# A recurrent attention block with a gated fp8-style feed-forward layer: layer-normed tokens turned by VectorE and a round trip through DRAM, and the cross terms of split products in the other order

## The edit

The tokens of groups 1 to 3 are no longer transposed by TensorE. VectorE normalises two tiles at a time (`stage_x`, four times for a group, in units of pairs 4 to 6 of the group before, or 3 to 6) and turns them in 32x32 blocks into `xres`; the SP queue stores that to DRAM and loads it back in four parts, which puts the blocks in place in `xn` (`turn_x`). ScalarE and VectorE split the turned tokens from `xn` (`split_staged_x`, `rest_staged_x`) instead of from PSUM. Since `xres` is also `finish`'s buffer, `finish` of tiles 2 and 3 moves into the next pair, ahead of the weights' `_lo` parts. Some loops over pairs are unrolled, and in the last pair output tiles 0 and 1 of the first batch are made head by head. In `product`, the second and third matmuls change places: `left_lo` x `right_hi` now comes before `left_hi` x `right_lo`. The first group's tokens are still transposed by TensorE.

```diff
+        x_staging = xres[:].rearrange("p s d -> p (s d)").rearrange("p (q t k c) -> p q t k c", q=QB, t=2, k=KT)
+
+        def staged_x(b, t):
+
+            half = xn[:, b * TT + t // 2 * 2:b * TT + t // 2 * 2 + 2, :].rearrange("p s d -> p (s d)")
+            return half.rearrange("p (a t k c) -> p t a k c", a=QB, t=2, k=KT)[:, t % 2]
...
+        def stage_of(n):
+
+            m = n % HP
+            if n < HP:
+                halves = {4: {3: 0}, 5: {3: 1}, 6: {1: 2, 3: 3}}
+            else:
+                halves = {3: {3: 0}, 4: {3: 1}, 5: {3: 2}, 6: {3: 3}}
+            return (n // HP + 1, halves[m]) if m in halves else None
+
+        def staged_half(stage, k, place, twice):
+
+            if stage is None or place != "before k" or k not in stage[1]:
+                return None
+            return stage[0], stage[1][k] // 2, stage[1][k] % 2
...
-            steps = {(0, "after z"): range(0, 4), (1, "before k"): range(4, 6)}
+            steps = {(0, "after z"): range(0, 4), (2, "after z") if n_is_change(n) else (1, "before k"): range(4, 6)}
...
+            def turn_x(group, b, half):
+
+                count = (group - 1) * 4 + b * 2 + half
+                sp.wait_ge(x_staged, count + 1)
+                sp.wait_ge(x_back, 16 * QB * count)
+                sp.dma_start(x_staged_rows, xres[:].rearrange("p s d -> p (s d)")).then_inc(x_stored, 16)
+                sp.wait_ge(x_stored, 16 * count + 16)
+                for q in range(QB):
+                    rows = x_staged_rows.rearrange("(a k) (b c) -> k a b c", a=QB, b=QB)[:, :, q, :]
+                    tiles = xn[q * B:(q + 1) * B, b * TT + 2 * half:b * TT + 2 * half + 2, :]
+                    sp.dma_start(tiles.rearrange("p s d -> p (s d)"), rows).then_inc(x_back, 16)
...
-                        sp.wait_ge(x_turned, next_group * GT + GT)
+                        sp.wait_ge(xT_lo_done, next_group * GT + GT)
...
                 nc.tensor.matmul(ps, left_hi, right_hi, start=first, stop=False, skip_group_check=True)
-                nc.tensor.matmul(ps, left_hi, right_lo, start=False, stop=False, skip_group_check=True)
-                return nc.tensor.matmul(ps, left_lo, right_hi, start=False, stop=last, skip_group_check=True)
+                nc.tensor.matmul(ps, left_lo, right_hi, start=False, stop=False, skip_group_check=True)
+                return nc.tensor.matmul(ps, left_hi, right_lo, start=False, stop=last, skip_group_check=True)
...
-                            if next_group is not None:
-                                pe.wait_ge(xT_lo_done, next_group * GT + TT)
                         count = n * 8 + (k - 2) * 2
-                        z_unit = u - 1 if h == 0 else u - 2
+                        z_unit = u - 1 if h == 0 and not (last and k == 2) else u - 2
                         pe.wait_ge(z_lo_done, z_unit + 1)
                         if k == 0 or (k == 2 and first):
                             pe.wait_ge(xT_lo_done, group_count(n) + GT)
+                        if last and k == 2:
+                            for i in range(2):
+                                project_out(0, i, count + 1 + i, heads=(0,))
+                            pe.wait_ge(z_lo_done, u)
+                            for i in range(2):
+                                project_out(0, i, count + 1 + i, heads=(1,))
+                            return
...
-                    if next_group is not None and h == 1:
-                        base = next_group * GT + b * TT
-                        pe.wait_ge(acc_done, n * 8 + 2 * k - 2)
-                        for t in range(2):
-                            front(b, t, base + t + 1)
...
-                            pe.wait_ge(xT_lo_done, next_group * GT + TT)
+                            pe.wait_ge(xT_lo_done, next_group * GT + 2)
                         pe.wait_ge(qk_lo_done, u * 2 + 3)
                         project_v(1 if k < 2 else 0, h)
-                    if next_group is not None and h == 1:
-                        for t in range(2, TT):
-                            front(b, t, base + t + 1)
                     if h == 0 and not (first and k == 0):
...
+            def split_staged_x(group, b, tiles):
+
+                if b == 0:
+                    act.wait_ge(qk_made, group * (HP * 8) - 4)
+                act.wait_ge(quant_step, (group * HP - 1) * 6 + b)
+                act.wait_ge(x_back, (group - 1) * (16 * QB * 4) + (b + 1) * (16 * QB * 2))
+                for t in tiles:
+                    tokens = xT_hi[:, :, b * SEQ + t * P:b * SEQ + (t + 1) * P].rearrange("p k (a c) -> p a k c", a=QB)
+                    nc.scalar.activation(tokens, staged_x(b, t), ACT.Copy).then_inc(xT_hi_done, 1)
...
+                    if next_group is not None and k == 1:
+                        split_staged_x(next_group, 0, (2, 3, 0, 1))
                     if more:
                         split_qk(1, u + 1, next_head)
-                    front = next_group is not None and h == 1
                     if not begin:
                         owner, pb, ph = (n, (k - 1) // 2, (k - 1) % 2) if k > 0 else (n - 1, 1, 1)
                         split_z(u - 1, head(owner, ph), pb, ph)
-                    if front:
-                        act.wait_ge(quant_step, n * 6 + b)
-                        for t in range(2):
-                            split_x(b, t, next_group * GT + b * TT + t + 1)
+                    if next_group is not None and k == 3:
+                        split_staged_x(next_group, 1, (2, 3, 0, 1))
                     if early and n == FFN_PAIR - 1 and k == 3:
                         square_roots(3, slice(GT, TILES))
-                    late = twice
+                    late = twice or next_group is not None
...
+                pool.wait_ge(x_stored, (group + 1) * (16 * 4))
...
+                if group is not None and not last:
+                    pool.wait_ge(xT_lo_done, (group + 1) * GT + TT)
                 if done_group is not None:
-                    finish(done_group, range(TT, TT + 2))
+                    pool.wait_ge(xT_lo_done, (done_group + 2) * GT)
+                    finish(done_group, range(2, TT + 2))
...
-                if group is not None and not last:
-                    finish(group, range(2, TT))
...
+            def stage_x(group, b, half):
+
+                if group > 1:
+                    for stored in out_stored:
+                        dve.wait_ge(stored, (group - 1) * (GT * 8))
+                dve.wait_ge(x_loaded[b], group * 16 + b * 16)
+                dve.wait_ge(x_stored, ((group - 1) * 4 + b * 2 + half) * 16)
+                at = b * TT + 2 * half
+                for t in range(at, at + 2):
+                    normalise(t, group * GT + t)
+                for i in range(2):
+                    dve.wait_ge(xn_ready, group * GT + at + i + 1)
+                    ins = nc.vector.transpose(x_staging[:, :, i, :, :].rearrange("p q k c -> p k q c"),
+                                              xn[:, at + i, :].rearrange("p (k q c) -> p k q c", q=QB, c=B))
+                ins.then_inc(x_staged, 1)
+
+            def rest_staged_x(group, b, tiles):
+
+                done = group * GT + b * TT + (tiles[0] + 2) % TT
+                for i, t in enumerate(tiles):
+                    dve.wait_ge(xT_hi_done, done + i + 1)
+                    hi, lo = (x[:, :, b * SEQ + t * P:b * SEQ + (t + 1) * P].rearrange("p k (a c) -> p a k c", a=QB)
+                              for x in (xT_hi, xT_lo))
+                    nc.vector.tensor_tensor(lo, staged_x(b, t), hi.bitcast(F32), ALU.subtract).then_inc(xT_lo_done, 1)
...
 
-                    front = next_group is not None and h == 1
-                    if front:
-                        add_tiles()
                     if more:
                         turn(u)
                     if gated is not None:
                         ffn_gate(gated)
-                    if (h == 1 and not first or k == 3) and not front:
+                    if h == 1 and not first or k == 3:
                         add_tiles()
+                    stage_part("before k")
+                    if next_group is not None and k == 1:
+                        rest_staged_x(next_group, 0, (2, 3))
                     if last and k == 1:
                         last_batch_before(range(TT, TT + 2))
                     quantise_part("before k")
@@ -1160,29 +1256,17 @@
                     if not begin:
                         owner, pb, ph = (n, (k - 1) // 2, (k - 1) % 2) if k > 0 else (n - 1, 1, 1)
                         rest_z(u - 1, head(owner, ph), pb, ph)
-                    if front:
-                        for t in range(2):
-                            rest_x(b, t, next_group * GT + b * TT + t + 1)
-
-                    def normalise_batch():
-
-                        dve.wait_ge(x_loaded[b], next_group * 16 + b * 16)
-                        for t in range(TT):
```

(74 more changed lines are left out.)

## The computation

```python
x = L0_attn_x                                   # (8, 512, 512) float32
xn = (x - mean(x)) / sqrt(var(x) + 1e-5)        # over the last axis
q, k, v = (einsum('bpd,hde->bphe', xn, W) + b for W, b in ((W_Q, b_Q), (W_K, b_K), (W_V, b_V)))  # 16 heads of 128
scores = where(causal, einsum('bqhe,bkhe->bhqk', q, k) / sqrt(128), -1e5)
z = einsum('bkhe,bhqk->bqhe', v, softmax(scores))
s = einsum('bqhe,hed->bqd', z, W_O) + b_O
x_dq, w_dq = rounded_to_fp8_and_back(xn), rounded_to_fp8_and_back(weight)   # scales from the largest |xn| and |weight|
y = einsum('bsd,od->bso', x_dq, w_dq) + ffn_bias
out = x + s * silu(y)
```

## The kernel as it stood

| | |
|---|---|
| median of 3 executions | 1972.76 us (1968.98 to 1974.34) |
| the profiled execution | 1968.62 us, span 1966.8 us |
| granted TensorE clock, mean | 0.999 |
| TensorE matmul (PE) | 1947.5 us busy, 99% of the span, 10824 matmuls |
| VectorE (DVE) | 1441.6 us busy, 73% |
| ScalarE (ACT) | 1283.4 us busy, 65% |
| GpSimd (POOL) | 422.4 us busy, 21% |
| DMA, mean over the span | 136 GB/s |
| chain that ended last | PE 96%, DVE 2%, ACT 1%, DMA 1% |
| longest sum of PE waits, on `pT_lo` (DVE) | 4.0 us in 4 waits |
| four `normalise` instructions (128x512 each) | 1.91 us |

### Its profile

How to read it: one execution, slowest core, us unless ns; L and a number is a source line. 1 busy time by engine, 2 the same in 40 slices (tenths; PEclk the granted TensorE clock), 3 DMA queues, 4 the chain that set the end, 5 groups by cost and what they waited for, 6 DMA issues and landing times.

```text
span 1966.8 us, 34603 instructions
## 1 busy us (share of the span) xinstructions
PE 1947.5 (99%) x10824; PEld 1694.3 (86%) x10824; DVE 1441.6 (73%) x3390; ACT 1283.4 (65%) x2975; POOL 422.4 (21%) x247
## 2 busy tenths in 40 slices
PE   8999999999999999999999999999999999999997
PEld 7888888888888888888888888888888888888886
DVE  6888877777766766766877667676687776677676
ACT  5777756666666666666666666666666666666564
POOL 1111101211531211122251121111235112211113
PEclk9999999999999999999999999999999999999999
DMA  5654364433754344444465543444446444443433
GB/s 188 188 150 147 114 177 126 123 108 110 231 157 123 116 118 120 126 135 123 119 209 153 137 124 101 120 131 123 134 125 208 138 124 137 122 115 114 136 103 97
DMA packets 215247, 267.86 MB, mean 136 GB/s; under 512 B 14529, under 2 KB 177905, under 8 KB 215153
## 3 DMA queue, kind: packets, MB, share of 16 engines
q1 hardware_dynamic: 210992, 253.05, 45.1%
q0 software_dynamic: 4160, 13.63, 2.1%
HBM read 175.01 MB, written 91.62 MB: 136 GB/s over the span
## 4 chain that ended last, share of the span: by engine, by line
PE 96%; DVE 2%; ACT 1%; DMA 1%; issue 0%; SPq 0%; DVEq 0%; POOL 0%; ACTq 0%
PE q_ps L357 12%; PE q_ps L359 12%; PE q_ps L358 12%; PE o_ps L359 6%; PE o_ps L357 6%; PE o_ps L358 6%; PE k_ps L357 6%; PE k_ps L358 6%; PE k_ps L359 6%; PE z_ps L357 4%; PE z_ps L359 4%; PE z_ps L358 3%; PE scores_ps L357 3%; PE scores_ps L359 3%; PE scores_ps L358 3%; PE k_ps L434 1%
## 5 line engine op out<-in xcount | busy, mean ns | idle before, releaser
L659 ACT ACTIVATE probs<-probs,least 128x128 f32<-128x128 f32 (+3 forms) x512 | 282.7, 553 | 236.3 <-DVE least L1118 233.9
L357 PE MATMUL q_ps<-wv_hi,xT_hi 128*128 128x256 f32 x1016 | 297.6, 293 | 0.0
L359 PE MATMUL q_ps<-wv_hi,xT_lo 128*128 128x256 f32 x1016 | 287.5, 283 | 0.0
L358 PE MATMUL q_ps<-wv_lo,xT_hi 128*128 128x256 f32 x1016 | 287.3, 283 | 0.0
L740 POOL TENSOR_TENSOR wo_lo<-raw_qk,wo_hi 128x1024 fp32r<-128x1024 f32 x32 | 76.8, 2400 | 933.6 <-ACT wo_hi L581 907.3
L740 POOL TENSOR_TENSOR wqk_lo<-raw_qk,wqk_hi 128x1024 fp32r<-128x1024 f32 x64 | 161.9, 2530 | 498.9 <-ACT wqk_hi L573 489.8
L1077 DVE TENSOR_TENSOR pT_lo<-turned,pT_hi 128x512 fp32r<-128x512 f32 x254 | 190.1, 781 | 79.7 <-ACT pT_hi L641 79.6
L675 ACT ACTIVATE probs<-probs,rowinv 128x128 f32<-128x128 f32 (+3 forms) x512 | 245.0, 555 | 0.5 <-DVE rowinv L1128 0.5
L1097 DVE STREAM_TRANSPOSE turned<-probs 128x128 f32<-128x128 f32 x762 | 235.5, 369 | 0.0
L1118 DVE CUSTOM_DVE_ANT_0 probs<-scores_ps,mask 128x128 f32<-128x128 f32 (+3 forms) x512 | 224.0, 486 | 6.7 <-issue 0.2
L357 PE MATMUL q_ps<-xT_hi,wqk_hi 128*128 128x512 f32 x512 | 206.6, 404 | 0.4 <-DVE v_lo L908 0.2
(11 more groups left out here) (154 smaller groups left out, 4493.0 us busy)
## 6 DMA issues: line engine op xcount, KB each, us to landing
turned_rows<-turned SPq DMA_DIRECT2D x127, 640.0 KB, 2.9
turned<-turned_rows SPq DMA_DIRECT2D x508, 160.0 KB, 3.3
raw_qk<-in_L_attn_W_Q_dram SPq DMA_DIRECT2D x64, 256.0 KB, 3.9
raw_qk<-in_L_attn_W_K_dram SPq DMA_DIRECT2D x64, 256.0 KB, 4.4
raw_v<-in_L_attn_W_V_dram SPq DMA_DIRECT2D x32, 512.0 KB, 5.2
raw_qk<-in_L_attn_W_O_dram SPq DMA_DIRECT2D x32, 512.0 KB, 5.0
xn<-in_L_attn_x_dram SPq DMA_DIRECT2D x9, 1024.0 KB, 9.2
gate<-in_L_attn_x_dram SPq DMA_DIRECT2D x6, 1024.0 KB, 8.2
```

The source lines that it names most:

```text
L357: nc.tensor.matmul(ps, left_hi, right_hi, start=first, stop=False, skip_group_check=True)
L358: nc.tensor.matmul(ps, left_hi, right_lo, start=False, stop=False, skip_group_check=True)
L359: return nc.tensor.matmul(ps, left_lo, right_hi, start=False, stop=last, skip_group_check=True)
L659: e = nc.scalar.activation(probs[:, cols], probs[:, cols], ACT.Exp, bias=least[:, i:i + 1], scale=-1.0, accum_out=rowsum[:, i:i + 1])
```

## Measured

The edit hardly moved the run time (+0.34%).

The changed kernel took 1977.80 us (median; 1973.35 to 1984.08) against 1969.77 us of the kernel before in the same comparison: a ratio of 1.0034, with a 95% interval of 1.0026 to 1.0041. By this ratio it is slower by 0.34%, 6.7 us; the two medians are 8.0 us apart. The profiled execution has a span of 1975.7 us, 8.9 us more than the one before, at a mean granted clock of 0.996.

The account below looks back on a forecast made before the run. The prediction took TensorE, busy for 99% of the span, to bound the kernel. It summed 10.5 + 1 - 3.4 to about 8 us less, 1964.5 us, between 1957 and 1973, with a chance of 0.62 for faster.

Parts of the forecast that it names:

- the allowance of 1 us for GpSimd's moved work: On GpSimd, whose moved work delays the weights' rests: some 1 us of added time allowed.
- The work taken off TensorE: TensorE's token transposes: twelve blocks of eight, about 0.88 us each, 10.5 us less.
- The order of the cross terms: In TensorE's products, the other order of the cross terms should cost or give nothing; k's matmuls start 0.23 and 0.22 us apart.
- The twelve steps in which VectorE turns tokens: VectorE's staging steps: normalising two tiles, about 0.95 us, and turning 1,024 columns, about 1.5 us, off the path if lateness stays hidden.
- a slack of 2.7 us: The rest of k ended 2.7 us before the scores needing it started, so a 2.5 us staging step just fits.
- feared 18 us: Strongest way to the other side: staging steps delay rests and maxima, TensorE waits 1.5 us in twelve units, about 1980 us.
- The 2.4 us allowed for semaphores in the steps: In VectorE's twelve staging steps: 0.2 us allowed in each for semaphores, 2.4 us of added time.
- for the turned probabilities it expected less waiting: Part of TensorE's 4.0 us of waits for the rest of the turned probabilities may go with the transposes.

## Review

### Why the prediction was wrong

The prediction said 8 us faster; the kernel became 0.34% slower, about 7 us. The step that failed is the allowance of 1 us for GpSimd's moved work; the main cause is that GpSimd now finishes a tile of the last group (tile 5) just when the turned probabilities are stored, and ahead of its parts of the weights. In the kernel before, this tile's residual load went out 6.0 us ahead of the store in the first of the groups; in the changed kernel it goes out 0.35 us ahead. With tile 5 finished behind v's weights, and tiles 6 and 7 one place later, the kernel took 0.9974 of the time before instead of 1.0034.

**The work taken off TensorE was worth what was forecast.** Twelve blocks of eight transposes at 0.88 us are 10.5 us. In the new trace the last matmuls of v's weighting are followed by v after 0.14 us instead of 1.02 us. With that tile finished later and ScalarE's split of the weights back in its old place, the same change ran at 0.9954 of the time before (0.9940 to 0.9968), which is about 9 us less.

**The order of the cross terms costs nothing, as forecast.** The kernel before with only this order ran at 1.0001 (0.9989 to 1.0013), and the whole change with the old order at 1.0036 (1.0023 to 1.0048), the same loss. The starts of k's matmuls are 0.22 to 0.23 us apart in either order.

**The twelve steps in which VectorE turns tokens did not delay TensorE, as forecast.** The forecast had 2.5 us for a step, inside a slack of 2.7 us, and feared 18 us from them. This was the way in which it saw the kernel become slower. In the changed kernel's trace one step is:

```profile
412.85 0.99 DVE L952 TENSOR_SCALAR xn<-xn,mv,rstd 128x512 f32<-128x512 f32 x2
413.76 1.29 DVE L967 STREAM_TRANSPOSE xres<-xn 128x512 f32<-128x512 f32 x2
414.98 0.71 DVE L988 SCALAR_TENSOR_TENSOR k_lo<-k_ps,bias,k_hi 128x512 fp32r<-128x512 f32 x1
```

It takes 2.1 us from 412.85 to 414.98. TensorE's wait for the rest of k is 1.3 us in sum, once, as before. Watching VectorE was right, but in the wrong place: it came late where the groups meet, beside GpSimd, and not in the steps. The 2.4 us allowed for semaphores in the steps show up in no wait of TensorE.

**The step that failed: "some 1 us for GpSimd".** `xres` now carries the turned tokens, so GpSimd can't finish tiles 2 and 3 before the next group's pair. The forecast saw this as a delay of the weights' rests and priced it at 1 us in all; for the turned probabilities it expected less waiting, not more. Together with ScalarE's later split it cost 5.9 us of waits for the weights, most of the 8.0 us that the waits for the turned probabilities grew by, and part of the clock:

- *The turned probabilities, the main cause.* TensorE's waits for them grew from 4.0 to 12.0 us. It stands for 2.3, 3.0 and 2.9 us, once in each of groups 2 to 4, and another 1.0 us came in the kernel's last pair, in every kernel with the change. GpSimd finishes tiles 2 to 5 in a row. This delays the probabilities in two ways. First, the residual load of tile 5, 256 KB, leaves within 0.35 us of the 640 KB store of the turned probabilities, and this store is followed by its loads after 5.1, 5.0 and 4.1 us, where it was 3.1 to 3.2 us. The Trainium skill, in "DMA: Bandwidth & Descriptors", section "Queues, rings and completion order", says that each DMA engine goes round between the queues that have work for it, packet by packet; the 5.1 against 3.2 us agree with a store that shares its engines with another queue's load. Second, GpSimd waits for that load and comes to its parts of the weights later, so that in two groups they run beside VectorE's rest of the turned probabilities, which takes longer, as shown further down. With that tile finished after v's weights the waits fell to 5.0 us and the ratio from 1.0034 to 0.9974 (0.9961 to 0.9987). With only the load left out they fell to 4.7 us, ratio 0.9984 (0.9968 to 1.0000).
- *The rest of the q and k weights.* ScalarE splits the first half of these weights behind v in a group's last pair, and GpSimd's rest of it starts at 491.49 us instead of 489.21. Two tiles stand between it and the rest of the second half, which ends at 512.06, when TensorE has waited for 2.3 us (5.9 us in three groups). With ScalarE's split put back this wait was gone.
- *The clock.* The forecast counted a wait at its own length. TensorE's granted clock fell to 0.50 (1.2 GHz) within 1.5 us behind one of these waits in each group, and each stretch cost 1.7 us more: 5.1 us for three. A fourth stretch (1.7 us) stands 15 us after the start of the profiled execution. Three of six profiles of kernels with the change have one there and neither of two without it; whether the change brings it stays open.

By the two profiled spans: -10.5 us of transposes, +8.0 and +5.9 us of waits, +6.8 us of the four half-clock stretches, and -1.7 us of a wait in the last pair that is gone make +8.5 us; the spans differ by 8.9 us.

**The second half of the delay: VectorE beside GpSimd.** VectorE's rest of the turned probabilities takes 1.46 us in most units, but where the groups meet it runs beside GpSimd's products:

```profile
548.75 1.28 POOL L842 TENSOR_TENSOR acc<-acc,gate 128x512 f32<-128x512 f32 x1
548.83 2.49 DVE L1165 TENSOR_TENSOR pT_lo<-turned,pT_hi 128x512 fp32r<-128x512 f32 x2 [2.95 <-ACT pT_hi L704]
```

It took 2.49, 3.32 and 5.26 us in pairs 8, 16 and 24, the first pairs of these groups, where the kernel before had 2.41, 2.00 and 2.21 us. In pair 8 the neighbour is the same product of `finish` as before. In pairs 16 and 24 it is also the `_lo` part of v's weights, 2.4 us long, which in the kernel before had ended by then. In all, the rest of the turned probabilities was ready 2.4, 3.0 and 3.4 us later after the store than before, 8.9 us. Half of this, 4.4 us, had passed when VectorE began (2.3, 1.7 and 0.4 us: the store's delay and what became of it), and the other half is VectorE's longer work (0.1, 1.3 and 3.1 us). So the load's collision with the store dominates in the first of these groups and VectorE's work beside GpSimd in the third. The Trainium skill, in "SBUF — State Buffer", section "SBUF: two separate sides", says that a VectorE operation with two inputs in SBUF and a GpSimd operation that reads SBUF exclude each other for a whole instruction; the longer times agree. No run here separates the two: finishing the tile later ended both, and so did leaving out its load, which brought the weights' parts 2.5 us forward. The division is thus read from one trace and is not shown by an experiment.

**Why one repair alone gave nothing.** The waits for the weights and for the turned probabilities lie in one chain. With only ScalarE's split of the weights put back where it was, the waits of 5.9 us went, and the time stayed at 1.0039 (1.0025 to 1.0053). In the first of the groups TensorE came to the turned probabilities 3.9 us sooner, but they were ready only 2.5 us sooner, and in the other two VectorE's rest took 5.35 us beside GpSimd; TensorE waited 3.7 us in each. With tile 5 finished later as well the ratio was 0.9954.

### What to carry to other kernels

- When a change lends a buffer to new work, follow the old users of that buffer first: what they do later, what stands behind them in their engine's order, and what their transfers will run beside. Here 10.5 us of gain were turned into a loss mostly by one tile's final product and sum, whose 256 KB load met a store that TensorE depended on and whose wait for it pushed other work beside VectorE's.
- A wait of 2 to 3 us on a full TensorE can cost 1.7 us more than its length, since a stretch at half clock may follow. Allow for it wherever a new wait of that length is possible.
- If one wait is removed and the time stays, look for the same time in the next wait of the chain before dropping the repair.

### What was not expected of the hardware

- Beside one 256 KB load from another queue, a 640 KB store took 5.1 and 5.0 us from its issue to the next one where the load had gone out 0.35 us ahead, and 4.1 us where it went out 0.02 us behind, against 3.1 to 3.2 us in the kernel before. Where the load went out 2.0 us ahead (with the cross terms in the old order, last of the three groups) the store took 3.1 us. The load is not all: without it one store still took 4.1 us.
- Two VectorE operations on SBUF inputs, 1.46 us in most units, took 5.3 us beside GpSimd products of 2.4 and 1.3 us (pair 24), and the first of them alone 4.5 us.
- In the eight profiles, leaving out their first 20 us, TensorE's granted clock fell to 0.50 at all seven waits of 2.7 to 3.7 us, and at six of the eleven waits of 2.1 to 2.3 us: in the changed kernel one of 2.3 us was followed by a stretch at half clock (512.1 us) and two others were not (551.4 and 999.1 us). At the waits of 0.9 to 1.7 us it stayed at 1.00. The fall came between 0.4 us before the end of the wait and 1.5 us behind it.
